# Attention and mixture of experts: half of the up weights and all down weights gathered from fp32, with a VectorE copy out of a staging area

### What does this kernel compute?

```python
def _swiglu(h):
    x_glu = jnp.minimum(h[..., ::2], LIMIT)
    x_lin = jnp.clip(h[..., 1::2], -LIMIT, LIMIT)
    return x_glu * jax.nn.sigmoid(ALPHA * x_glu) * (x_lin + 1.0)
...
        logits = t @ gate_w + gate_b
        top_v, top_i = jax.lax.top_k(logits, K)
        probs = jax.nn.softmax(top_v, axis=-1)
        w = jnp.zeros((T, E), t.dtype).at[jnp.arange(T)[:, None], top_i].set(probs)
        def body(acc, ew):
            w1, b1, w2, b2, we = ew
            h = _swiglu(t @ w1 + b1)
            y = h @ w2 + b2
            return (acc + we[:, None] * y, None)
...
    # 8 x 2048 tokens of width 1024; attention: 16 heads, chunks of 512 with the chunk before
    # E = 8 experts, K = 2 of them for each token, inner width 2048
    x = x + _layernorm(_L0_attn_ref(_layernorm(x, axis=-1), L0_attn_w_qkv, L0_attn_w_out), axis=-1)
    x = x + _layernorm(_L0_ffn_ref(_layernorm(x, axis=-1), L0_ffn_norm_scale, L0_ffn_gate_w, L0_ffn_gate_b, L0_ffn_mlp1_w, L0_ffn_mlp1_b, L0_ffn_mlp2_w, L0_ffn_mlp2_b), axis=-1)
```

### What was edited?

Of an expert's four up units two (`wua`) are still rewritten to bf16 during attention and gathered as before. The other two (`wuc`) are not rewritten: they are gathered straight from fp32, cast on the way, into a staging area of SBUF, midway through the blocks of the expert before. In every block VectorE copies 128x8192 bf16 for each of the two units into the place PE reads; its source is the staging area where the next block has a new expert, and the place itself where not. The down weights are gathered from fp32 too, into place, two units in one gather. Biases b1 get two buffers, filled a block ahead; `hf`, `xtm` and `ysb` lose one buffer each. After the routing VectorE computes indices for the staging and a mask of the blocks that begin a new expert.

```diff
-U = 4
+U, NP = 4, 2
...
-    wup_d = nc.dram_tensor("wup", [E * U * 128, UW], F32, kind="ExternalInput")
-    wdn_d = nc.dram_tensor("wdn", [E * U * 128, DW], F32, kind="ExternalInput")
-    b1_d = nc.dram_tensor("b1", [E * 2, 2 * 1024], F32, kind="ExternalInput")
+    wua_d = nc.dram_tensor("wua", [E * NP * 128, UW], F32, kind="ExternalInput")
+    wuc_d = nc.dram_tensor("wuc", [E * NP * 128, UW], F32, kind="ExternalInput")
+    wdn_d = nc.dram_tensor("wdn", [E * NP * 128, 2 * DW], F32, kind="ExternalInput")
+    b1_d = nc.dram_tensor("b1", [E, U * 1024], F32, kind="ExternalInput")
...
-    wub_d = nc.dram_tensor("wub", [E * U * 128, UW], BF16)
-    wdb_d = nc.dram_tensor("wdb", [E * U * 128, DW], BF16)
+    wub_d = nc.dram_tensor("wub", [E * NP * 128, UW], BF16)
...
-            r0 = i * U * 128
-            e.dma_start(out=wub_d[r0:r0 + U * 128, :], in_=wup_d[r0:r0 + U * 128, :],
+            r0 = i * NP * 128
+            e.dma_start(out=wub_d[r0:r0 + NP * 128, :], in_=wua_d[r0:r0 + NP * 128, :],
                         max_dma_last_dim=8192).then_inc(wbf_st[i], 16)
-            e.dma_start(out=wdb_d[r0:r0 + U * 128, :], in_=wdn_d[r0:r0 + U * 128, :],
-                        max_dma_last_dim=8192).then_inc(wbf_st[i], 16)
 
...
-    wup = [at(f"wup{u}", [128, UW], BF16, base + u * 2 * UW) for u in range(U)]
-    o = base + U * 2 * UW
-    wdn = [at(f"wdn{u}", [128, DW], BF16, o + u * 2 * DW) for u in range(U)]
-    o += U * 2 * DW
-    NZ = 12
-    zin = [at(f"zin{i}", [128, D], F32, o + i * 4096) for i in range(NZ)]
-    o += 4 * UW + 4 * DW
-    b1bc = at("b1bc", [128, U * 1024], F32, o)
-    xnr = [at(f"xnr{i}", [128, D], F32, o + i * 4096) for i in range(2)]
-    t2r = [at(f"t2r{i}", [128, D], BF16, o + 8192 + i * 2048) for i in range(2)]
-    o += U * 4096
+    wupa = [at(f"wupa{u}", [128, UW], BF16, base + u * 2 * UW) for u in range(NP)]
+    o = base + NP * 2 * UW
+    wdn = [at(f"wdn{j}", [128, 2 * DW], BF16, o + j * 4 * DW) for j in range(NP)]
+    dn0 = o
+    o += NP * 4 * DW
+    wupc = at("wupc", [128, 2 * NP * UW], BF16, o)
+    spare = o + NP * 2 * UW
+    o += 2 * NP * 2 * UW
+    b1bc = [at(f"b1bc{i}", [128, U * 1024], F32, o + i * 4096 * U) for i in range(2)]
...
-    xtm = [at(f"xtm{i}", [128, D], BF16, o + i * 2048) for i in range(3)]
-    o += 3 * 2048
+    xtm = [at(f"xtm{i}", [128, D], BF16, o + i * 2048) for i in range(2)]
...
-    hf = [at(f"hf{i}", [128, 4 * B], BF16, o + i * 1024) for i in range(3)]
-    o += 3 * 1024
-    ysb = [at(f"ysb{i}", [128, D], F32, o + i * 4096) for i in range(2)]
...
+    hf = [at(f"hf{i}", [128, 4 * B], BF16, o + i * 1024) for i in range(2)]
+    o += 2 * 1024
+    ysb = at("ysb", [128, D], F32, o)
...
-            if tt % 4 == 0:
-                e.wait_ge(up_mm, (NB - 1) * U + tt // 4 + 1)
+            if tt == 0:
+                e.wait_ge(cp_ok, NP * (NB - 1))
+            elif tt == 8:
+                e.wait_ge(l_ok, (NB - 1) * U)
+            elif tt == 12:
+                e.wait_ge(up_mm, (NB - 1) * U + 1)
...
+        def stage(t, j):
+            fetch(wupc[:, (NP + j) * UW:(NP + j + 1) * UW], wuc_d, sti[:, NP * t + j:NP * t + j + 1], w_most, st_in[j])
+
+        for i in range(2):
+            e.wait_ge(x1_st[i], 8 * NT)
+        for j in range(NP):
+            e.dma_start(out=wupc[:, j * UW:(j + 1) * UW], in_=wuc_d[j * 128:(j + 1) * 128, :],
+                        max_dma_last_dim=8192).then_inc(up_in[NP + j], 16)
+        e.wait_ge(wbf_st[0], 16)
+        for u in range(NP):
+            e.dma_start(out=wupa[u][:, :], in_=wub_d[u * 128:(u + 1) * 128, :]).then_inc(up_in[u], 16)
         e.wait_ge(g_mm, NT)
-        e.wait_ge(xn_ok, NT)
-        for u in range(U):
-            e.dma_start(out=wdn[u][:, :], in_=wdb_d[u * 128:(u + 1) * 128, :]).then_inc(dn_in[u], 16)
         for i in range(2):
             e.wait_ge(t2_st[i], 8 * NT)
             e.wait_ge(xn_st[i], 8 * NT)
-        for h in range(2):
-            e.dma_start(out=b1bc[:, h * 2048:(h + 1) * 2048],
-                        in_=b1_d[h:h + 1, :].broadcast_to([128, 2048])).then_inc(b1_in[h], 16)
+        for j in range(NP):
+            e.dma_start(out=wdn[j][:, :], in_=wdn_d[j * 128:(j + 1) * 128, :]).then_inc(dn_in[j], 16)
+        e.wait_ge(xn_ok, NT)
+        e.dma_start(out=b1bc[0][:, :], in_=b1_d[0:1, :].broadcast_to([128, U * 1024])).then_inc(b1_in[0], 16)
         e.dma_start(out=b2bc[:, :], in_=b2_d[0:1, :].broadcast_to([128, D])).then_inc(b2_in, 16)
-        for u in range(U):
-            if u == 2:
-                e.wait_ge(lst_mm, 1)
-            e.dma_start(out=wup[u][:, :], in_=wub_d[u * 128:(u + 1) * 128, :]).then_inc(up_in[u], 16)
 
         e.wait_ge(idx_ok, 1)
         tokens(0)
         tokens(1)
+        e.wait_ge(nxt_ok, 1)
+        for j in range(NP):
+            stage(0, j)
         for b in range(NB):
             nb = b + 1
+            if 1 <= nb < E:
+                e.wait_ge(wbf_st[nb], 16)
+            if b + 2 < NB:
+                e.wait_ge(xT_mm, b + 1)
+                tokens(b + 2)
             if nb < NB:
-                if nb < E:
-                    e.wait_ge(wbf_st[nb], 32)
+                if b >= 1:
+                    e.wait_ge(l_ok, b * U)
+                fetch(b1bc[nb % 2][:, :], b1_d, b1i[:, nb:nb + 1], b_most, b1_in[nb % 2])
+                e.wait_ge(up_mm, b * U + 1)
+                fetch(wupa[0][:, :], wub_d, dni[:, NP * nb:NP * nb + 1], w_most, up_in[0])
             if b >= 1:
-                e.wait_ge(dn_mm, (b - 1) * U + 3)
-                fetch(wdn[2][:, :], wdb_d, widx[:, b * U + 2:b * U + 3], w_most, dn_in[2])
-            if b + 2 < NB:
-                if b >= 1:
-                    e.wait_ge(xT_mm, b)
-                tokens(b + 2)
-            if b >= 1:
-                e.wait_ge(dn_mm, (b - 1) * U + 4)
-                fetch(wdn[3][:, :], wdb_d, widx[:, b * U + 3:b * U + 4], w_most, dn_in[3])
+                e.wait_ge(dn_mm, b * U)
+                fetch(wdn[1][:, :], wdn_d, dni[:, NP * b + 1:NP * b + 2], w_most, dn_in[1])
             if nb < NB:
-                e.wait_ge(up_mm, b * U + 1)
-                fetch(wup[0][:, :], wub_d, widx[:, nb * U:nb * U + 1], w_most, up_in[0])
                 e.wait_ge(up_mm, b * U + 2)
-                fetch(wup[1][:, :], wub_d, widx[:, nb * U + 1:nb * U + 2], w_most, up_in[1])
-                e.wait_ge(l_ok, b * U + 2)
-                fetch(b1bc[:, 0:2048], b1_d, b1i[:, 2 * nb:2 * nb + 1], b1_most, b1_in[0])
+                fetch(wupa[1][:, :], wub_d, dni[:, NP * nb + 1:NP * nb + 2], w_most, up_in[1])
             if b >= 1:
                 add_rows(b - 1)
                 e.wait_ge(ye_ok, b)
-                fetch(b2bc[:, :], b2_d, b2i[:, b:b + 1], b2_most, b2_in)
+                fetch(b2bc[:, :], b2_d, b2i[:, b:b + 1], b_most, b2_in)
             if nb < NB:
-                e.wait_ge(up_mm, b * U + 3)
-                fetch(wup[2][:, :], wub_d, widx[:, nb * U + 2:nb * U + 3], w_most, up_in[2])
-                e.wait_ge(dn_mm, b * U + 1)
-                fetch(wdn[0][:, :], wdb_d, widx[:, nb * U:nb * U + 1], w_most, dn_in[0])
-                e.wait_ge(up_mm, b * U + 4)
-                fetch(wup[3][:, :], wub_d, widx[:, nb * U + 3:nb * U + 4], w_most, up_in[3])
                 e.wait_ge(dn_mm, b * U + 2)
-                fetch(wdn[1][:, :], wdb_d, widx[:, nb * U + 1:nb * U + 2], w_most, dn_in[1])
-                e.wait_ge(l_ok, b * U + 4)
-                fetch(b1bc[:, 2048:4096], b1_d, b1i[:, 2 * nb + 1:2 * nb + 2], b1_most, b1_in[1])
+                fetch(wdn[0][:, :], wdn_d, dni[:, NP * nb:NP * nb + 1], w_most, dn_in[0])
+                if nb + 1 < NB:
+                    for j in range(NP):
+                        e.wait_ge(cp_ok, NP * b + j + 1)
+                        stage(nb, j)
...
-        e.wait_ge(up_in[u], 16 * (b + 1))
+        if u < NP:
+            e.wait_ge(up_in[u], 16 * (b + 1))
+        elif b == 0:
+            e.wait_ge(up_in[u], 16)
+        else:
+            e.wait_ge(cp_ok, NP * (b - 1) + u - NP + 1)
+        w = wupa[u] if u < NP else wupc
+        w0 = 0 if u < NP else (u - NP) * UW
         if n >= 2:
             e.wait_ge(l_ok, n - 1)
         for g in range(2):
             for kc in range(KC):
                 mm = e.matmul(psU[n % 2][:, g * 512:(g + 1) * 512], xfm[b % 2][:, kc * B:(kc + 1) * B],
-                              wup[u][:, kc * 1024 + g * 512:kc * 1024 + (g + 1) * 512], start=(kc == 0), stop=(kc == KC - 1))
+                              w[:, w0 + kc * 1024 + g * 512:w0 + kc * 1024 + (g + 1) * 512], start=(kc == 0), stop=(kc == KC - 1))
...
-        e.wait_ge(dn_in[u], 16 * (b + 1))
+        e.wait_ge(dn_in[u // 2], 16 * (b + 1))
...
+        for j in range(NP):
+            e.scalar_tensor_tensor(cv[:, :, j], s["nb"], float(2 + j), s["kk"], OP.mult, OP.add)
+        e.drain()
+        e.tensor_scalar(s["cw"], s["cv"], 4.0, None, OP.is_ge)
```

(174 more changed lines are left out.)

25 lines of the change are left out of this document (12 added, 13 removed).

### What did one profiled run look like?

The page is one execution under the profiler, slowest core; times in us unless marked ns, Lnnn a source line. Parts: engine busy times, 40 slices in busy tenths (PEclk is TensorE's granted clock), DMA queues, the critical chain, the costliest instruction groups (busy, mean ns, idle before and its releaser), DMA issues.

```text
span 2283.8 us, 27724 instructions; the slowest of 8 cores (2239.2 to 2283.8 us)
## 1 busy us (share of the span) xinstructions
PE 1617.8 (71%) x8168; PEld 748.6 (33%) x8168; DVE 1022.5 (45%) x1624; ACT 718.2 (31%) x1295; POOL 591.5 (26%) x558
## 2 busy tenths in 40 slices
PE   0777788788888740013829989988888788989940
PEld 0223233233233210013814434434333344434420
DVE  6355566566555420131334434434343343434438
ACT  0144455555555530012403223222121222222323
POOL 2000000000000000000005645645454454545526
PEclk9899998999999775555559999999998999999975
DMA  9999999999999999999481382285565854272185
GB/s 166 122 132 112 127 147 133 115 142 143 118 124 129 131 134 146 165 143 149 177 271 19 38 295 33 38 295 159 169 182 140 292 171 157 32 286 48 24 258 211
DMA packets 124766, 335.35 MB, mean 147 GB/s; under 512 B 55568, under 2 KB 61712, under 8 KB 114384
## 3 DMA queue, kind: packets, MB, share of 16 engines
q0 software_dynamic: 102624, 261.57, 64.9%
q1 hardware_dynamic: 22000, 72.01, 10.2%
HBM read 863.80 MB, written 150.47 MB: 444 GB/s over the span
## 4 chain that ended last, share of the span: by engine, by line
PE 41%; DMA 19%; DVE 14%; issue 8%; DVEq 7%; another core or an unknown queue 7%; ACT 3%; POOL 1%; ACTq 1%; POOLq 0%; SPq 0%
PE psU L890 12%; PE psY L911 7%; DMA b1bc<-b,b1i 5%; DVE mxv L373 5%; DMA wup<-wub,widx 5%; PE psP L505 4%; DMA t<-t2r 3%; PE psS L553 3%; PE psT L575 2%; DMA x<-xre 2%; PE psO L594 2%; PE psS L554 2%; PE psS L556 2%; DVEq L1182 2%
## 5 line engine op out<-in xcount | busy, mean ns | idle before, releaser
L890 PE MATMUL psU<-wup,xfm 128*128 128x512 bf16 x2496 | 585.8, 389 | 46.6 <-DMA wup<-wub,widx 43.7
L1164 DVE TENSOR_TENSOR gt<-psU,b1bc 128x512 f32<-128x512 f32 x156 | 107.5, 689 | 572.2 <-PE psU L890 214.7
L890 PEld LDWEIGHTS psU<-wup,xfm 128*128 128x128 bf16 x2496 | 241.6, 100 | 326.6 <-issue 81.3
L911 PE MATMUL psY<-wdn,hf 128*128 128x512 bf16 x1248 | 303.4, 387 | 56.2 <-ACT hf L954 37.0
L468 ACT ACTIVATE attnT<-psT 128x512 bf16<-128x512 f32 x448 | 222.0, 507 | 305.9 <-PE psT L578 134.5
L373 DVE TENSOR_REDUCE mxv<-psS 128x1 f32<-128x768 f32 (+7 forms) x256 | 228.2, 891 | 198.8 <-PE psS L556 197.4
L948 ACT ACTIVATE gt<-gt 128x512 f32<-128x512 f32 x156 | 98.2, 630 | 611.9 <-DVE gt L1164 531.4
L505 PE MATMUL psP<-t1fm,wqk 128*128 128x512 bf16 x512 | 185.3, 402 | 26.9 <-DVE kaug L367 22.4
L744 POOL DMA_INDIRECT wdn<-wdb,widx x152 | 152.8, 1005 | 159.7 <-PE psY L911 126.9
L911 PEld LDWEIGHTS psY<-wdn,hf 128*128 128x128 bf16 x1248 | 120.6, 99 | 217.8 <-issue 84.8
L762 POOL DMA_DIRECT2D wdn<-wdb x4 | 2.1, 540 | 700.1 <-PE psV L865 700.1
(11 more groups left out here) (206 smaller groups left out, 1966.9 us busy)
## 6 DMA issues: line engine op xcount, KB each, us to landing
wub<-wup POOLq DMA_DIRECT2D x8, 8192.0 KB, 538.8
wdb<-wdn POOLq DMA_DIRECT2D x8, 4096.0 KB, 576.5
xln<-x SPq DMA_DIRECT2D x16, 512.0 KB, 14.9
xre<-x SPq DMA_DIRECT2D x16, 512.0 KB, 15.0
x<-xre SPq DMA_DIRECT2D x16, 512.0 KB, 14.9
xres<-x SPq DMA_DIRECT2D x4, 2048.0 KB, 71.0
zt<-xnr SPq DMA_DIRECT2D x16, 512.0 KB, 3.9
wup<-wub POOLq DMA_DIRECT2D x4, 2048.0 KB
```

The source lines that it names most:

```text
L890: mm = e.matmul(psU[n % 2][:, g * 512:(g + 1) * 512], xfm[b % 2][:, kc * B:(kc + 1) * B], wup[u][:, kc * 1024 + g * 512:kc * 1024 + (g + 1 ...
L911: mm = e.matmul(psY[:, t * 512:(t + 1) * 512], hf[m % 3][:, c * B:(c + 1) * B], wdn[u][:, c * D + t * 512:c * D + (t + 1) * 512], start=(u ...
L1164: e.tensor_tensor(g[:, :], ps[:, 0:512], b1bc[:, u * 1024:u * 1024 + 512], OP.add).then_inc(g_ok, 1)
```

### What were the times without the change?

| what | value |
|---|---|
| median of 3 runs | 2285.38 us (2276.37 to 2395.35) |
| the profiled execution, its time and its span | 2285.38 us, span 2283.8 us (core 5) |
| all cores | 2239.2 to 2283.8 us, mean granted clock 0.860 to 0.875 |
| busy share PE, DVE, ACT, POOL | 71%, 45%, 31%, 26% |
| DMA share 0 to 800 us, 950 to 1000 us | 1.00 to 1.02, 0.99 |
| PE busy 900 to 1000 us | 0.00 us |
| PE and DVE busy 1200 to 1300 us, granted clock | 97.64 us, 49.05 us, 1.00 |
| PE busy 1700 to 1800 us, DMA share there | 78.23 us, 0.72 |
| an up rewrite of 8192 KB, issue to landing | 538.8 us |
| DVE L1172, L1164, L1165, L1167, mean of one | 692, 689, 680, 458 ns |
| DVE L1201, mean of one, 78 of them | 679 ns |

### What did the forecast say?

Attention was taken as bound by PE and VectorE, the passage by DMA engines, the expert stage by PE except transfer waits at new experts. Sum: 2285 - 128 - 60 + 20 = 2117, taken as 2115 us, between 2030 and 2210.

### Did it help?

Faster: a run takes 4.0% less time than it did.

The changed kernel takes 2188.19 us (median), the kernel before 2305.55 us in the same rounds; the ratio is 0.9595, with a 95% interval from 0.9561 to 0.963 (the medians hold runs in which one die was slowed down, the ratio does not). In a second timing on another occasion it was 2184.25 us and 0.9557 (0.9525 to 0.9589). So the change is faster by about 4%: some 92 us by the first ratio, 101 us by the second. The forecast was 2115 us from 2285, 170 us or 7%: the right side and inside the range, but almost twice the gain that came.

What follows compares the result with a forecast made beforehand.

Steps and rivals of the forecast that it cites:

- The passage is bound by the rewrite queue and gets 128 us shorter: Between attention and experts, 828 to 1191 us: PE waits behind rewrite transfers; with the queue empty, 235 us instead of 363.
- the gate: In the passage after the change: sixteen gate tiles, estimated at 85 us.
- five terms: Passage after the change: last stores 15 us, xres 55, statistics 30, gate tiles 85, routing and first tokens 50; together 235.
- the statistics: In the passage after the change: statistics, estimated at 30 us.
- routing with the first tokens: At the end of the passage after the change: routing and first tokens, estimated at 50 us.
- the last stores: In the passage after the change: the last stores, estimated at 15 us.
- the read-back: In the passage after the change: reading back xres, estimated at 55 us, sharing the engines with the first fp32 weights.
- Attention stays: Attention, until about 828 us: its time stays the same, since few of its waits end with a transfer.
- New experts cost about 100 us of the stage, and 60 us of it come back: Expert stage, 1000 us: blocks alone about 900, new experts about 100; 60 us return, with most VectorE bias waits gone.
- Staging half of up early takes it out of the way: Expert stage: the staged half of the up weights comes early; counted within the 60 us taken back.
- Two copies a block cost 20 us: Expert stage, VectorE: two 128x8192 bf16 copies of about 2.4 us each, charged 0.5 us a block, 20 us in all.
- The rival: Expert stage: copies near 9 us each make VectorE the bound, 29 us a block, ending near 2340 us; slower given 0.06.

### Why was the prediction right in direction and almost twice too large?

The main cause of the outcome has two sides. Weights that no longer have to be rewritten during attention empty the DMA queue before attention ends, and the passage from attention to the experts gets about 145 us shorter (first up product at 1046 us instead of 1192). But weights gathered from fp32 while experts change cost the expert stage: it went from 969 to 1025 us on the median core, as TensorE stood waiting for them. The down weights carry most of this. With only them rewritten to bf16 again, and all else as changed, the kernel took 2098 us instead of 2184, and the stage 947 us, less than before the change.

Point by point:

- *The passage is bound by the rewrite queue and gets 128 us shorter.* Right, and a little small. The queue was empty after about 400 us, the residual stores fell from 13 to 21 us to 2.8 us, the gate ran at 5.0 us a tile throughout, and about 145 us came. Of the five terms the gate (77 us against 85), the statistics (20 against 30) and routing with the first tokens (42 against 50) came out shorter, the last stores (21 against 15) and the read-back (57 against 55) longer.
- *Attention stays.* Right: the windows from 200 to 800 us have PE busy 491 us in both kernels. Its last residual is now added at 844 instead of 878 us, as that no longer waits for stores; this is part of the passage's gain.
- *New experts cost about 100 us of the stage, and 60 us of it come back.* This is the step that failed. The cost before was of the right size: 118 us above the 851 us that the stage takes with no weight moved. It did not shrink; it rose to 174 us, so that the term of 60 us back was 56 us lost. The wait of VectorE for biases (155.6 us before) did go, but TensorE's own waits for weights rose from 44 us to 159 us on the slowest core: 88.1 us for up and 70.8 us for down weights. The forecast had named both ingredients, twice the source bytes and only about 16 us for the down weights to land, and priced neither. The down gathers that TensorE waited for took 19.5 to 29.3 us in the chain of waits, against those 16.
- *Staging half of up early takes it out of the way.* Only in part. With the staged up units from bf16, and down weights left in fp32, the kernel took 2152 us, 32 us less; with the down weights from bf16, 86 us less. Each saves 4 MB of source bytes for each expert, and about the same busy time of the DMA engines. So a byte due at the change costs more than one staged ahead, but staging ahead is not free, as the second staging gather can stand directly in front of the next expert's up gather (issued 4 us ahead of one that took 42.6 us to land). It costs time even where no expert changes: twice in the slowest core's chain (3.7 and 2.2 us) TensorE waited for an up gather that moved nothing and only stood behind a staging gather.
- *Two copies a block cost 20 us.* Right within what can be told: they took 2298 ns each (forecast 2.4 us), undisturbed blocks kept their 22.06 us, and with the copies cut to 64 columns the kernel took 2172 us, 12 us less, with overlapping intervals. The 2.4 us came out right, but not from the row it was said to come from: 556 ns for 1248 elements, scaled up to 8192, is 3.65 us. The Trainium skill ("VectorE: DVE Perf Modes", "The perf-mode tier table (the rule you actually need)") puts a bf16 copy within SBUF at four elements a cycle. The trace agrees: 128x8192 in 2298 ns, or 0.28 ns an element.
- *The rival, copies at one element a cycle and near 9 us each, ending near 2340 us.* It did not happen, by the same 2298 ns.
- *The clock.* It was no term of the sum and does not explain the loss: with no weight moved TensorE ran at a granted clock of 1.00 in the expert stage, and its busy time there was 904 us before and 905 us changed. Mean clocks over the whole span were 0.860 to 0.875 before, 0.872 to 0.886 after.

In sums: 145 us from the passage, less 56 in the expert stage (copies included), is 89 us; measured were 92 and 101 us in the two timings. With the expert stage right, the forecast would have been 2285 - 128 + 56 = 2213 us; with the passage right too, 2196 us.

Left open: whether the cost of the fp32 gathers is that of their source bytes or of the cast on the way, as putting bf16 in place takes both away at once. The size is plain in the traces: a DMA packet of 16 KB of bf16 weights most often took 611 ns where its source was bf16 and 1227 ns where it was fp32, twice the time for twice the source bytes. Nor was a kernel tried with both parts from bf16, as that is the full rewrite again.

Not tested either: the biases. Each of their two new buffers is filled at a new expert, 14 gathers of 2 MB in the trace where before there were 14 of 1 MB, and each is issued directly ahead of the gather of the next block's first up unit. By the 611 ns above, 128 packets on 16 engines are about 5 us of queue each (an estimate). How much of the 88.1 us of waits for up weights is due to them no run shows.

### What carries over to other kernels?

Moving a conversion from a background stage into the stage that uses the data frees the one and loads the other: price both, the second by the time a transfer has until its reader comes (here 16 us for gathers that took 20 to 29). Before giving up a rewrite in the background, ask how much of it the background has room for. Here the queue was idle from 400 us to the end of attention at about 830, and rewriting 64 MB there instead of 32 delayed nothing and gave back 86 us.

### What did the runs show of the hardware that was not expected?

A wait for data costs TensorE (PE) more than its length. After a wait for up weights the next up product took 5.2 to 6.4 us instead of 3.45, and a down product after a wait mostly 3.57 instead of 1.73 us; over the eight waits for up weights in this core's chain the up products alone lost 17.8 us. From the chain of waits of the changed kernel:

```profile
1213.19 24.04 DMA wupa<-wub,dni
1237.47 5.20 PE psU L908 x16
1244.62 3.45 PE psU L908 x16
1250.57 19.53 DMA wdn<-wdn,dni
1270.23 3.57 PE psY L929 x8
```

The granted clock shows why: around the longest wait, from 1670 to 1690 us, it was 0.50, which is the lower of the two levels, 1.2 instead of 2.4 GHz, and the 8 matmuls at the end of that stretch took 3.13 us; single matmuls of the stage took up to 634 ns where 379 is the median. The Trainium skill ("TensorE: Matmul & The Clock Gate", "What's actually happening") describes the lower level as the default state, which activity releases. The rows agree: it stood at 0.50 where the engine had been idle. With no weights moved TensorE was busy 862 us in the expert stage; with the waits of the changed kernel 905 us, and 904 us in the kernel before. By that floor both kernels pay some 40 us this way.

The copies slow the issue of gathers on GpSimd. Groups by form of GpSimd (busy us, mean ns), first with the copies, then with the copies cut to 64 columns:

```profile
L755 POOL DMA_INDIRECT wdn<-wdn,dni x76 | 142.0, 1869 | 152.3 <-PE psY L929 134.5 <-issue 17.9
L766 POOL DMA_INDIRECT zt<-ysb,sidx x39 | 86.7, 2222 | 263.0 <-ACT ysb L995 238.1 <-issue 24.9
```

```profile
L755 POOL DMA_INDIRECT wdn<-wdn,dni x76 | 85.0, 1119 | 222.3 <-PE psY L929 209.9 <-issue 11.4 <-DVE wupc L1266 0.9
L766 POOL DMA_INDIRECT zt<-ysb,sidx x39 | 63.0, 1615 | 265.9 <-ACT ysb L995 240.5 <-issue 25.4
```

A down gather takes 1869 ns to issue beside the copies and 1119 without, the adding of rows 2222 and 1615 ns. The Trainium skill ("SBUF — State Buffer", "SBUF: two separate sides") says that VectorE holds the port pair which it shares with GpSimd for the length of such a copy, and that GpSimd cannot write descriptors meanwhile. The numbers agree. Here it costs little: it is part of the 12 us, not clear of noise, that the shortened copies gave.
